# A vision tower on one core: second routing batch enlarged, B and C spread by one transfer, short k-tiles side by side

**Profile.** How to read it: one execution, slowest core, us unless ns; L and a number is a source line. 1 busy time by engine, 2 the same in 40 slices (tenths; PEclk the granted TensorE clock), 3 DMA queues, 4 the chain that set the end, 5 groups by cost and what they waited for, 6 DMA issues and landing times.

```text
span 604.9 us, 7179 instructions
## 1 busy us (share of the span) xinstructions
PE 539.5 (89%) x1961; PEld 301.6 (50%) x1961; DVE 389.6 (64%) x833; ACT 253.1 (42%) x495; POOL 164.2 (27%) x145
## 2 busy tenths in 40 slices
PE   6899989999999999999989899648989893999990
PEld 2334334444443444444434344236878783888880
DVE  1121877879879889889999798977883630222220
ACT  0134534544444445355344453572434542344430
POOL 0000000000000000000038782007877476355443
PEclk9899999999999999999999899956999998899996
DMA  8978999999999999999999997876556665676620
GB/s 340 361 245 191 329 268 300 347 264 296 326 262 317 304 242 363 290 261 360 281 267 371 262 344 220 194 212 148 158 160 189 166 200 158 199 204 197 189 91 0
DMA packets 47271, 149.41 MB, mean 247 GB/s; under 512 B 7072, under 2 KB 20051, under 8 KB 45184
## 3 DMA queue, kind: packets, MB, share of 16 engines
q1 hardware_dynamic: 41648, 138.36, 76.0%
q0 software_dynamic: 4512, 8.87, 4.3%
q10 hardware_dynamic: 1072, 1.73, 0.8%
HBM read 138.55 MB, written 11.10 MB: 247 GB/s over the span
## 4 chain that ended last, share of the span: by engine, by line
PE 56%; DMA 16%; DVE 13%; issue 5%; DVEq 4%; SPq 2%; ACT 1%; ACTq 1%; POOL 1%; POOLq 0%
PE ps L397 24%; DMA ring<-x_main 10%; PE ps_up L526 9%; PE ps L538 9%; DVEq L773 4%; DMA bc_scratch<-bcs 3%; DMA par<-late 2%; DVE dB L845 2%; PE ps L484 2%; PE ps L405 2%; DVE dB L839 2%; PE ps L462 1%; PE ps_up L441 1%; PE ps L517 1%; PE ps_up L436 1%
## 5 line engine op out<-in xcount | busy, mean ns | idle before, releaser
L397 PE MATMUL ps<-ring,wt 128*128 128x512 f32 x576 | 273.5, 611 | 10.2 <-DMA wt<-w_main 6.0
L1177 POOL DMA_INDIRECT expert_scratch<-hrow,slot x65 | 89.7, 1379 | 372.8 <-DVE slot L1016 353.6
L397 PEld LDWEIGHTS ps<-ring,wt 128*128 128x128 f32 x576 | 104.2, 192 | 137.7 <-issue 120.4
L1185 POOL DMA_INDIRECT tokens_out<-ys,ring x76 | 74.3, 978 | 58.4 <-DVE ys L1084 39.8
L526 PE MATMUL ps_up<-wt,ring 128*128 128x256 f32 x304 | 77.2, 400 | 2.5 <-ACT wt L702 1.9
L1084 DVE SCALAR_TENSOR_TENSOR ys<-ps,ring 128x128 f32<-128x128 f32 x76 | 23.1, 345 | 78.2 <-PE ps L549 78.2
L538 PE MATMUL ps<-ring 128*128 128x256 f32 x304 | 72.7, 382 | 0.3 <-ACT wt L715 0.3
L891 DVE TENSOR_TENSOR_SCAN dB<-dA,dB 128x2080 f32<-128x2080 f32 x16 | 71.9, 4492 | 1.5
L668 ACT ACTIVATE dA<-delta,acol 128x256 f32<-128x256 f32 x128 | 52.8, 495 | 33.2 <-DVE delta L903 33.2
L526 PEld LDWEIGHTS ps_up<-wt,ring 128*128 128x128 f32 x304 | 58.1, 202 | 10.1 <-issue 3.1
L538 PEld LDWEIGHTS ps<-ring 128*128 128x128 f32 x304 | 58.5, 193 | 8.8 <-issue 0.6
(11 more groups left out here) (165 smaller groups left out, 496.8 us busy)
## 6 DMA issues: line engine op xcount, KB each, us to landing
ring<-x_main SPq DMA_DIRECT2D x96, 768.0 KB, 12.5
bcr<-bc_scratch SPq DMA_DIRECT2D x32, 1040.0 KB, 11.0
ring<-w SPq DMA_DIRECT2D x76, 256.0 KB, 3.0
ring<-expert_scratch SPq DMA_DIRECT2D x38, 138.0 KB, 2.8
ring_rem<-x_rem SPq DMA_DIRECT2D x16, 96.0 KB, 16.0
tokens_out<-ys,ring POOLq DMA_INDIRECT x76, 3.1
wt<-w_main ACTq DMA_DIRECT2D x6, 192.0 KB, 9.4
expert_scratch<-hrow,slot POOLq DMA_INDIRECT x65, 6.4
```

The lines of the kernel that those rows point to most:

```text
L397: m = pe.matmul(psT[c % 2][:, :], wt[:, t, :], ring[:, t // SK, (t % SK) * CW:(t % SK + 1) * CW], start=(t == 0), stop=False)
L1177: nc.gpsimd.indirect_dma_start(out=xsd, out_offset=bass.IndirectOffsetOnAxis(ap=slot[:, t:t + 1], axis=0), in_=hrow[:, t, :], in_offset=No ...
L1185: nc.gpsimd.indirect_dma_start(out=out.rearrange("b l d -> (b l) d"), out_offset=bass.IndirectOffsetOnAxis(ap=x[:, O_TK:O_TK + 1].bitcast( ...
```

**Starting point.**

- time, median of 3 runs: 606.76 us (606.42 to 609.18)
- the profiled execution: 606.91 us, span 604.9 us
- TensorE (PE) busy: 539.5 us, 89%
- VectorE (DVE) busy: 389.6 us, 64%
- ScalarE (ACT) busy: 253.1 us, 42%
- GpSimd (POOL) busy: 164.2 us, 27%
- moved by DMA: 149.41 MB, mean 247 GB/s

**Task.**

```python
# 1. tokens: 64 patches per image, 28 x 28 x 3 = 2352 numbers each
h = concat([class_token, patches @ W.T + b], axis=1) * pos_embed     # (128, 65, 128)

# 2. selective state scan over the 65 tokens of an image
xy = layernorm(h)
v, hs = split(xy @ in_proj_w.T)                                      # 64 channels each
v  = silu(dwconv3(v));  hs = silu(dwconv3(hs))
dt, B, C = split(hs @ hs_proj_w.T, [8, 16])                          # 8 + 8 + 8 columns
delta = softplus(dt @ dt_proj_w.T + 2 * dt_proj_b)
s = exp(delta * A) * s + delta * B * hs                              # 8 states per channel, token by token
y = sum(s * C, states) + hs * D
h = h + concat([v, y]) @ out_proj_w.T

# 3. top-1 mixture of 6 experts, capacity 65 tokens per expert and image
xn = layernorm(h);  p = softmax(xn @ w_gating);  e = argmax(p)
g  = p1 / (p1 + p2 + 1e-9)                       # the two largest of p
h  = h + g * (gelu(layernorm(xn) * gamma @ w1[e]) @ w2[e])           # 128 -> 512 -> 128
```

**Patch.** Four things are changed together. The second routing batch gets chunk 13 as well, so it holds tiles 32 to 55, and the last batch holds tiles 56 to 64; the blocks per batch become 11, 12 and 15. The class tokens are put through the output projection right after the last chunk's, in other columns of the same PSUM banks, and the orders of work of the last chunks on TensorE, ScalarE, VectorE and GpSimd are changed with that. B and C are stored eight times each in the scratch by two transfers, and spread to all 128 partitions by one transfer that reads from the 16 stored copies instead of two that read one copy each. The short k-tiles of two neighbouring chunks lie in partitions 0 to 47 and 64 to 111 of one buffer, and their matmuls are issued one after the other at the end of the even chunk, on different row groups; that of the odd chunk opens its accumulation there.

```diff
...
-BATCH = [(0, 32), (32, 52), (52, NT)]
+BATCH = [(0, 32), (32, 56), (56, NT)]
...
 NU, NW, NY, NN = 14, 3, 6, 4
+NR = 8
...
         ring = sb("ring", [128, SLOTS, SK * CW])
-        ring_rem = sb("ring_rem", [KR, 2, CW])
+        ring_rem = sb("ring_rem", [128, 2, CW])
         wt = sb("wt", [128, KT - 1, D])
-        wt_rem = sb("wt_rem", [KR, D])
+        wt_rem = sb("wt_rem", [128, D])
...
         zcls = sb("zcls", [128, 2, G, HB])
-        h2T = sb("h2T", [128, CW])
+        h2T = sb("h2T", [128, CW + 128])
...
         xsd = nc.dram_tensor("expert_scratch", [(E * RB + 1) * XR, RW], F32).ap()
-        bcd = nc.dram_tensor("bc_scratch", [2, 32, FW], F32).ap()
+        bcd = nc.dram_tensor("bc_scratch", [2, 2 * NR, 2 * NS, FW], F32).ap()
...
             def load_rem(c):
-                if c >= 2:
-                    sp.wait_ge(s_ring_used, (SLOTS + 1) * (c - 1))
-                sp.dma_start(ring_rem[:, c % 2, :], x_rem[c]).then_inc(s_rem[c % 2], 16)
+                p, r = c // 2, CH * (c % 2)
+                if p >= 2:
+                    sp.wait_ge(s_ring_used, (SLOTS + 1) * (2 * (p - 2) + 1))
+                sp.dma_start(ring_rem[r:r + KR, p % 2, :], x_rem[c]).then_inc(s_rem[p % 2], 16)
...
                 if k >= 2:
-                    sp.wait_ge(s_bcr, 32 * (k - 1))
-                sp.dma_start(bcd[k % 2], bcs[:, :]).then_inc(s_bcw, 16)
+                    sp.wait_ge(s_bcr[k % 2], 16 * (k // 2))
+                for half in range(2):
+                    src = bcs[16 * half:16 * half + 16, :].rearrange("p (o f) -> p o f", o=1)
+                    sp.dma_start(bcd[k % 2, NR * half:NR * half + NR].rearrange("g j f -> j g f"),
+                                 src.broadcast_to([16, NR, FW])).then_inc(s_bcw, 16)
             def spread_bc(k):
-                sp.wait_ge(s_bcw, 16 * (k + 1))
+                sp.wait_ge(s_bcw, 32 * (k + 1))
                 if k >= 2:
                     sp.wait_ge(s_dbu, k - 1)
                     sp.wait_ge(s_hc, k - 1)
-                for half in range(2):
-                    src = bcd[k % 2, 16 * half:16 * half + 16, :].rearrange("(o j) f -> o (j f)", o=1)
-                    sp.dma_start(bcr[CH * half:CH * half + CH, k % 2, :],
-                                 src.broadcast_to([CH, 2 * NS * FW])).then_inc(s_bcr, 16)
+                src = bcd[k % 2].rearrange("g (j o) f -> g o (j f)", o=1)
+                sp.dma_start(bcr[:, k % 2, :], src.broadcast_to([2 * NR, CH // NR, 2 * NS * FW])).then_inc(s_bcr[k % 2], 16)
...
             load_rem(0)
+            load_rem(1)
             for c in range(PERIODS):
-                if c + 1 < G:
-                    load_rem(c + 1)
+                if c % 2 == 0 and c + 2 < G:
+                    load_rem(c + 2)
+                    load_rem(c + 3)
...
                         pe.wait_ge(s_slot[t // SK], 16 * (c + 1))
-                    if t == 0 and c >= 2:
+                    if t == 0 and c >= 2 and c % 2 == 0:
                         pe.wait_ge(s_h, c - 1)
+                    last = t == KT - 2 and c % 2 == 1
                     m = pe.matmul(psT[c % 2][:, :], wt[:, t, :], ring[:, t // SK, (t % SK) * CW:(t % SK + 1) * CW],
-                                  start=(t == 0), stop=False)
+                                  start=(t == 0 and c % 2 == 0), stop=last)
                     if t % SK == SK - 1:
-                        m.then_inc(s_ring_used, 1)
-                else:
+                        m.then_inc(s_ring_used, 2 if last else 1)
+                elif c % 2 == 0:
+                    p = c // 2
                     if c == 0:
-                        pe.wait_ge(s_wt[SLOTS], 16)
-                    pe.wait_ge(s_rem[c % 2], 16 * (c // 2 + 1))
-                    pe.matmul(psT[c % 2][:, :], wt_rem[:, :], ring_rem[:, c % 2, :], start=False, stop=True).then_inc(s_ring_used, 1)
+                        pe.wait_ge(s_wrem, 32)
+                    else:
+                        pe.wait_ge(s_h, c)
+                    pe.wait_ge(s_rem[p % 2], 32 * (p // 2 + 1))
+                    for i in range(2):
+                        r = slice(CH * i, CH * i + KR)
+                        m = pe.matmul(psT[i][:, :], wt_rem[r, :], ring_rem[r, p % 2, :], start=(i == 1), stop=(i == 0))
+                    m.then_inc(s_ring_used, 1)
...
                 pe.wait_ge(s_zc, G)
-                pe.wait_ge(s_hrow, 2 * G)
                 for half in range(2):
                     for i in range(2):
-                        m = pe.matmul(psO[:, 64 * half:64 * half + 64], wo[:, 2 * half + i, :],
+                        m = pe.matmul(psO[:, 384 + 64 * half:448 + 64 * half], wo[:, 2 * half + i, :],
                                       zcls[:, i, :, :].rearrange("p c b -> p (c b)"), start=(i == 0), stop=(i == 1))
                 m.then_inc(s_op, 1)
             def class_row():
-                pe.wait_ge(s_h2, G + 1)
-                pe.matmul(psR[:, 0:IW], h2T[:, 0:128], iw[:, :], start=True, stop=True).then_inc(s_tr, 1)
+                pe.matmul(psR[:, 2 * IW:3 * IW], h2T[:, CW:CW + 128], iw[:, :], start=True, stop=True).then_inc(s_tr, 1)
...
             out_proj(G - 2)
-            expert_step(5)
+            for a in range(5, 7):
+                expert_step(a)
             rows(G - 2)
-            for a in range(6, 9):
+            for a in range(7, 11):
                 expert_step(a)
             out_proj(G - 1)
-            expert_step(9)
-            rows(G - 1)
-            expert_step(10)
             class_out()
             expert_step(11)
+            rows(G - 1)
             class_row()
-            expert_step(12)
+            for a in range(12, 15):
+                expert_step(a)
             ranks(2, G)
-            for a in range(13, NXT + 3):
+            for a in range(15, NXT + 3):
                 expert_step(a)
         @block.scalar
         def _(act):
             for t in range(SLOTS):
                 act.dma_start(wt[:, SK * t:SK * t + SK, :], w_main[:, SK * t:SK * t + SK, :]).then_inc(s_wt[t], 16)
-            act.dma_start(wt_rem[:, :], w_rem).then_inc(s_wt[SLOTS], 16)
+            for r in (0, CH):
+                act.dma_start(wt_rem[r:r + KR, :], w_rem).then_inc(s_wrem, 16)
...
                 for j, src in enumerate((psR, psO)):
-                    act.wait_ge(s_tr, 2 * k + j + 1)
+                    act.wait_ge(s_tr, 2 * k + j + 1 if k < G - 1 else 2 * G + 1)
...
             rstd(G - 1)
-            route_rstd(1, G - 3)
             class_columns(G - 3)
             silu_tables()
             silu(G - 1)
             log_exp_tables()
             copy_rows(G - 3)
             bc_and_z(G - 1)
+            route_rstd(1, G - 2)
+            decay(G - 1)
             route_exp(1)
-            decay(G - 1)
             gelu_tables()
             for a in range(0, 5):
                 expert_step(a)
             class_columns(G - 2)
-            expert_step(5)
+            for a in range(5, 7):
+                expert_step(a)
             copy_rows(G - 2)
-            for a in range(6, 9):
+            for a in range(7, 11):
                 expert_step(a)
             class_columns(G - 1)
-            expert_step(9)
+            expert_step(11)
             copy_rows(G - 1)
-            expert_step(10)
-            expert_step(11)
-            act.wait_ge(s_tr, 2 * G + 1)
-            nc.scalar.activation(hrow[:, NT - 1, 0:IW], psR[:, 0:IW], ACT.Copy).then_inc(s_hrow, 1)
+            nc.scalar.activation(hrow[:, NT - 1, 0:IW], psR[:, 2 * IW:3 * IW], ACT.Copy).then_inc(s_hrow, 1)
+            expert_step(12)
+            expert_step(13)
             log_exp_tables()
             route_rstd(2, G + 1)
             route_exp(2)
             gelu_tables()
-            for a in range(12, NXT + 2):
+            for a in range(14, NXT + 2):
...
             inputs(G - 2)
+            stats(G - 3)
+            softplus(G - 1)
             route_mask(1)
-            softplus(G - 1)
...
             times_c(G - 2)
+            expert_step(0)
             state_sum(G - 2)
-            expert_step(0)
             inputs(G - 1)
             expert_step(1)
+            route_list(1)
+            expert_step(2)
+            residual(G - 2)
             scan(G - 1)
-            residual(G - 2)
-            expert_step(2)
+            expert_step(3)
             times_c(G - 1)
-            expert_step(3)
+            expert_step(4)
             state_sum(G - 1)
-            expert_step(4)
-            stats(G - 3)
-            route_list(1)
             expert_step(5)
             stats(G - 2)
+            expert_step(6)
+            expert_step(7)
             residual(G - 1)
-            expert_step(6)
             class_residual()
-            expert_step(7)
+            expert_step(8)
             stats(G - 1)
-            expert_step(8)
             class_stats()
+            expert_step(9)
+            expert_step(10)
             route_mask(2)
-            expert_step(9)
+            expert_step(11)
```

(28 more changed lines are left out.)

**Predicted.** The prediction took TensorE to set the pace of the token projection and state scan up to 384 us. Its terms: 606.8 - 6 (short k-tiles) - 1 (B and C) + 4 (routing) - 4 (shorter stops) = 599.8 us; range 592 to 607.

**Outcome.** Run time went up by 2.8%.

| | before | after |
|---|---|---|
| median | 606.59 us (606.05 to 609.18, 4 runs) | 624.23 us (622.80 to 625.36, 4 runs) |
| ratio, 95% interval | | 1.0278 (1.0253 to 1.0303) |
| span of the profiled run | 604.9 us | 620.9 us |
| PE, DVE busy | 539.5, 389.6 us | 534.4, 389.3 us |
| moved by DMA | 149.41 MB, 247 GB/s | 153.16 MB, 247 GB/s |

A forecast was written before the change was run, and what follows sets the result against it.

The forecast's parts named there:

- TensorE hardly waits for transfers, so the new path of B and C is worth 1 us: Token stage: TensorE waits only 0.8 us in 140 for transfers, so a quicker spread of B and C gains 1 us.
- The growth of the store from 33 to 266 KB: Token stage: storing eight copies of B and C enlarges the store from 33 to 266 KB; no time was put on it.
- Eight copies to read from may shorten the spread: Spread of B and C, median 10.0 us for 1 MB a half: eight copies may shorten it, counted as 1 us.
- Short k-tiles side by side give 6 us: Token projection: pairing 48-row k-tiles on rows 0 and 64 hides one per pair, about 7 us over eight pairs, 6 counted.
- Later routing, 4 us: Second batch waits for chunk 13; mask and statistics of 24 tiles move ahead of scan and first expert rows, about 4 us later.
- 4 us back, as residuals, statistics and list are no longer bunched: TensorE, busy 35.1 of 40 us from 440 to 480: spreading the bunched work shortens its stops, about 4 us back.
- The stop ahead of the last batch stays: TensorE's stop from 501.0 to 514.6 us stays, two expert blocks later, as SyncE's order of pad stores and load is unchanged.
- The strongest way to the other side: Routing delay and longer scatters hold up GpSimd's stores and VectorE's buffers, 10 us; side-by-side gain lost: 610 us; slower 0.10.

**Why the prediction was wrong.**

**The main cause is the eight stored copies of B and C.** They add 233 KB of writes in rows of 1040 bytes to each chunk, 3.7 MB in all (14.82 against 11.10 MB written), to a stage whose transfer engines had hardly any time left. With the copies stored and the spread left as it was, the kernel took 617.61 us against 606.05, a ratio of 1.0212 (1.0175 to 1.0248). With the new spread and the copies stored for the first two chunks only (later chunks then read seven stale copies of eight, by the same transfers) it took 608.16 us, 1.0034 (1.0005 to 1.0064). The whole change made it 1.0278: the new stores and the new spread without the rest gave 1.0149 (1.0087 to 1.0210), about 9 us, and the rest without them 1.0123 (1.0077 to 1.0169), about 7.4 us. The prediction had no term for the cost of the stores.

**The step that failed: "TensorE hardly waits for transfers, so the new path of B and C is worth 1 us", and in the better direction.** The prediction read 0.8 us of waiting in 140 as slack of the transfer engines. There was hardly any. In one interval between two chunks of the kernel before, 22.93 us long, TensorE is busy for 22.93 us and the main transfer queue for 99.7% of all sixteen engines' time, at 308 GB/s; in another, 22.92 us long, TensorE again throughout and the transfer engines for 94%. The prediction had the stage's transfer share of 97% in hand and gave it no weight.

Its size fits bytes over rate, as an estimate. At the 304 GB/s of the changed kernel, 0.233 MB more are 0.77 us a chunk, 11.5 us over 15 intervals; the spacing of the chunks grew from 23.49 to 24.23 us, 11.1 us over the 15. The mean share of the transfer engines from 60 to 370 us was 0.97 before and 0.98 after. The waits are where it shows: in the same stretch TensorE waits 20.4 us for input (4.1 before), VectorE 18.1 us for B and C (4.4 before).

The growth of the store from 33 to 266 KB was seen, but given no price. The busy time of the main transfer queue over the whole kernel shows one: 76.0% of 604.9 us is 459.7 us before, and 459.8 us with the new spread and the copies stored for two chunks only; with all copies stored it is 469.4 us beside the new spread, 472.9 us beside the old and 476.9 us in the whole change, 10 to 17 us more of all sixteen engines. The 3.73 MB by which this queue's bytes grew (142.09 against 138.36) would be 12.4 us at the stage's mean of 301 GB/s. How much of the cost is busy time of the engines, and how much that SyncE issues its loads later while it waits for a store to land, was not tried apart.

**"Eight copies to read from may shorten the spread": they did not.** Of the two halves of 1040 KB, issued 0.5 us apart, the first landed after 7.2 to 10.3 us and the second after 11.6 to 14.9 us, a median of 10.0 us over both kinds from 200 to 340 us. So the spread as a whole took 12.1 to 15.5 us from its first issue, and the one transfer of 2080 KB takes 12.1 to 15.5 us too.

**"Short k-tiles side by side give 6 us": the mechanism was right, the gain was not to be had.** From 200 to 340 us their twelve instructions fell from 6.7 to 3.4 us, and over the whole kernel their 32 from 18.0 to 9.0, where the prediction counted 7 us less. The Trainium skill, "TensorE: Matmul & The Clock Gate", section "Why this matters for your kernels", has matmuls of fewer than 128 rows run concurrently when they lie in distinct row groups; by these 3.4 us the trace agrees. But with the short k-tiles paired and nothing else changed the kernel took 608.85 us against 604.78, 1.0043 (1.0011 to 1.0075). From the first chunk's tokens to the last chunk's it took 352.7 us against 352.4, and TensorE's wait for input rose from 4.1 to 8.7 us: with the transfers nearly full, the chunks did not follow faster. In the trace the small loss lies ahead of the first chunk's tokens, taken 2.0 us later; its cause was not tried apart.

**"Later routing, 4 us": right.** The larger second batch was to put its routing about 4 us later. From where the last chunk's tokens are taken from PSUM to the slots of that batch are 28.5 us instead of 25.3, and the first full run of expert matmuls is 3.2 us later in the same measure.

**"4 us back, as residuals, statistics and list are no longer bunched": wrong.** They were bunched in another place. The chain of waits of the kernel after, 436 to 470 us (start us, us, what), shows the new stops:

```profile
437.76 1.73 PE ps L552 x8
...
440.44 1.29 DVE dB L860
...
443.98 2.27 DVEq L788
...
447.25 0.33 DVE full L1040
...
452.68 0.66 DVE h2T L900 x2
453.49 2.89 issue
456.38 1.83 DVEq L788
458.20 0.27 DVE wt L1086
...
458.95 1.73 PE ps_up L540 x8
```

Between the rows of two expert blocks VectorE does the state sum of the last chunk but one and the last chunk's product with B (440.44 to 446.00 us; the product is the row of 2.27 us), then the list of the second batch (from 447.25 us), then a residual and the last scan (452.68 to 457.97 us; the scan is the rows of 2.89 and 1.83 us). TensorE is idle for 7.6 us of the 94.1 us from its first full run of expert matmuls to the stop ahead of the last batch, 5.9 us of them for expert rows of VectorE; before it was 6.5 us of 86.0, of them 3.8 us for such rows. Net of the two blocks moved the stretch took 94.1 - 7.8 = 86.3 us instead of 86.0, where 4 us less was forecast.

So the larger batch, the class tokens and the new orders of work together gained nothing and cost the later routing. With only the path of B and C put back as it was, the changed kernel took 612.12 us against 604.78, 1.0123 (1.0077 to 1.0169); 1.0123 / 1.0043 leaves 1.0080, about 5 us, for these three, and by the two intervals it may be anything from 1 to 8 us. They were not run apart from each other.

**"The stop ahead of the last batch stays": right.** It is 14.1 us long, 14.7 before.

The strongest way to the other side that the prediction named, GpSimd's stores and scatters holding things up, was not it: most of the loss lay in the token stage, where it looked for a gain of 7 us.

**What to carry to other kernels.**

When a stage shows both a nearly full TensorE and a transfer share near 100%, treat them as two limits that lie close together. Here taking work from TensorE gave nothing, and adding 3% to the bytes cost at once. So give every added transfer a price, its bytes over the stage's rate (0.233 MB / 304 GB/s = 0.77 us a chunk, where 0.74 us was measured), and set it to nothing only where the share leaves room for it. A short list of waits on DMA does not show that room. Moving expert or routing work later in a fixed order is only a gain if something else does not have to be done in the same place.

**What the runs showed of the hardware that was not expected.**

- A transfer from DRAM whose outermost dimension was 2 (two rows of 16,640 bytes, each broadcast to 64 partitions) ran at a mean of 54 GB/s, and the kernel took 1162.67 us. With sixteen outermost rows, the new spread as it was changed, the same bytes landed in 12.9 us. The Trainium skill, "DMA: Bandwidth & Descriptors", section "Rules for kernel authors", says that the slowest dimension that isn't 1 sets the number of engines, so that an outermost dimension of c below 16 keeps the transfer to at most c. The trace agrees: while the slow transfer ran, from 436 to 459 us, its queue took 12.5% of the sixteen engines' time, and 2 of 16 is an eighth.
- In the kernel after, the GB/s line over two chunks stands at about 420 while patches are loaded and at about 220 for two stretches of some nine slices; 9 x 1.2 us x 0.221 MB/us = 2.4 MB, about one spread of 2.1 MB each. In the kernel before, from 121.33 to 167.40 us, the low stretches stand at 231 GB/s for eight slices of 1.15 us, which is 2.1 MB, between stretches of mostly 384 to 433. The spread thus goes at roughly half the rate of the patches, both when it reads one copy and when it reads eight, and the transfer engines count as busy in either stretch. What holds it there was not tried.
- In the token stage of the traces the last tokens were taken 6.6 us later with the new path of B and C alone, 2.3 us later with the pairs alone, and 12.6 us later in the whole change. That the two cost more together than apart is not shown: these are single executions, the executions with the new path alone range from 611.46 to 617.13 us, and over the whole kernel the change's two halves multiply to 1.0274, against 1.0278 for the whole.
